# Step 0's last quad of row tiles searched as two pairs, with the first pair handed on in between

## The diff under test

The first three quads of step 0 and all of step 1 keep their order. Step 0's last quad (tiles 12 to 15) runs all four probes and `settle` for tiles 12 and 13; then these are kept, checked within the first probe of tiles 14 and 15, and released; then tiles 14 and 15 are searched, kept, checked and released. The check inside a probe stands before the probe's last pass, whatever its width. On GpSimd `z_first` of tiles 10 and 11 moves ahead of the last flag sum.

```diff
-                if 0 < k < NP - 2:
+                if 0 < k < NP - 1:
                     z_first(2 * k - 2)
                     z_first(2 * k - 1)
-            for t in range(NT - 6, NT):
+            for t in range(NT - G4, NT):
                 z_first(t)
...
-                    if meanwhile and len(passes) == 3:
+                    if meanwhile and len(passes) == n - 1:
                         meanwhile(passes[-1])
...
+            def last_quad_by_pairs():
+
+                T = NT - G4
+                k = T // 2 - 2
+                half = len(PROBES[0]) // 2
+                begin(T)
+                for h in range(2):
+                    keep_pair(0, k + h)
+                    probe_round(0, T, half * h, lambda latest: check_pair(0, k + h, latest), 2)
+                    release_pair(0, k + h)
+                    for n in range(half * h + 1, half * (h + 1)):
+                        probe_round(0, T, n, None, 2)
+                qk_low(1, 0, qk_banks[0])
+                qk_low(1, 1, qk_banks[1])
+                finish_search(0, T, 2)
+                dve.nop()
+                fresh()
+                keep_pair(0, k + 2)
+                probe_round(0, T + 2, 0, lambda latest: check_pair(0, k + 2, latest), 2)
+                release_pair(0, k + 2)
+                for n in range(1, len(PROBES[0])):
+                    probe_round(0, T + 2, n, None, 2)
+                    if n == 1:
+                        qk_low(1, 2, qk_banks[0])
+                finish_search(0, T + 2, 2)
+                dve.nop()
+                fresh()
+                keep_pair(0, k + 3)
+                inverse_sums()
+                check_pair(0, k + 3)
+                release_pair(0, k + 3)
+                qk_low(1, 3, qk_banks[1])
...
-                for q in range(1, NQ):
+                for q in range(1, NQ - 1 if s == 0 else NQ):
...
-                k = (S0 + NT) // 2 - 2
-                keep_pair(s, k)
-                keep_pair(s, k + 1)
                 if s == 0:
-                    inverse_sums()
-                    qk_low(1, 2, qk_banks[0])
-                    for h in range(2):
-                        check_pair(s, k + h)
-                        release_pair(s, k + h)
-                    qk_low(1, 3, qk_banks[1])
+                    last_quad_by_pairs()
```

More of the change, by code:

```diff
@@ L938, in begin, with probe_round @@
                 link(dve.tensor_copy(hi[:, C, 1], target[:, C]))
-            def probe_round(s, T, n, meanwhile=None):
-                C = parts(T, G4)[0]
+            def probe_round(s, T, n, meanwhile=None, width=G4):
+                C, B = parts(T, width)
                 if n == 0:
@@ L945, in probe_round, with finish_search @@
                 if PROBES[s][n] == "g":
-                    link(dve.tensor_tensor(cur[:, C, 0], lo[:, C, 0], step[:, :, n], ALU.mult))
+                    link(dve.tensor_tensor(cur[:, C, 0], lo[:, C, 0], step[:, B, n], ALU.mult))
                 else:
-                    interpolate(s, T, G4, main)
-                probe(T, G4, main, meanwhile)
-            def finish_search(s, T):
+                    interpolate(s, T, width, main)
+                probe(T, width, main, meanwhile)
+            def finish_search(s, T, width=G4):
                 if s == 0:
-                    interpolate(s, T, G4, main)
-                    near_end(T, G4, main)
-                    settle(cur, T, G4, main)
-                else:
-                    settle(hi, T, G4, main)
+                    interpolate(s, T, width, main)
+                    near_end(T, width, main)
+                    settle(cur, T, width, main)
+                else:
+                    settle(hi, T, width, main)
+            def last_quad_by_pairs():
[29 more added lines that the diff above has]
+                qk_low(1, 3, qk_banks[1])
             def keep_pair(s, k):
@@ L1056, in _ @@
                             row_max(T + G4 + 2 * h)
-                        elif s == 0 and h == 1:
-                            qk_low(1, 0, qk_banks[0])
-                            qk_low(1, 1, qk_banks[1])
                         for n in range(half * h + 1, half * (h + 1)):
@@ L1066, in _ @@
                     fresh()
-                k = (S0 + NT) // 2 - 2
-                keep_pair(s, k)
-                keep_pair(s, k + 1)
                 if s == 0:
-                    inverse_sums()
-                    qk_low(1, 2, qk_banks[0])
-                    for h in range(2):
-                        check_pair(s, k + h)
-                        release_pair(s, k + h)
-                    qk_low(1, 3, qk_banks[1])
-                else:
+                    last_quad_by_pairs()
+                else:
+                    k = (S0 + NT) // 2 - 2
+                    keep_pair(s, k)
+                    keep_pair(s, k + 1)
                     T = 2 * k
```

## What the kernel has to compute

```python
def _adj_from_feats(Xa, W1, W2, W3):
    logits = (Xa @ W1) @ W2 @ (Xa @ W3).T
    idx = jnp.argsort(-logits, axis=1)
    csum = jnp.cumsum(jax.nn.softmax(jnp.take_along_axis(logits, idx, axis=1), axis=1), axis=1)
    k_i = jnp.sum(csum < 0.9, axis=1) + 1
    ...
    return jax.nn.softmax(masked, axis=1)

for s in range(2):
    A = _adj_from_feats(Xa, W1, W2, W3)
    Xf, Xb, Xa = Rf @ Xf, Rb @ Xb, A @ Xa
    Z = Z + (Xf @ U1[s] + Xb @ U2[s] + Xa @ U3[s])
```

## Where the time went without the edit

| what | us |
| --- | --- |
| median of three runs (1708.24 to 1712.6) | 1710.61 |
| the profiled execution, its time | 1712.1 |
| the profiled execution, its span | 1710.3 |
| VectorE busy in the span | 1348.1 (79%) |
| TensorE busy in the span | 1176.3 (69%) |
| chain that ended last: VectorE, TensorE, issue | 54%, 24%, 11% |
| TensorE idle before tile 12's transposes at 510.34 | 24.19 |
| 498 to 509: TensorE busy, VectorE busy | 0.00, 10.19 |
| 509 to 562: TensorE busy, VectorE busy | 43.19, 1.42 |

### Profiler output for the unedited kernel

How to read it: one execution, slowest core, us unless ns; L and a number is a source line. 1 busy time by engine, 2 the same in 40 slices (tenths; PEclk the granted TensorE clock), 3 DMA queues, 4 the chain that set the end, 5 groups by cost and what they waited for, 6 DMA issues and landing times.

```text
span 1710.3 us, 13629 instructions
## 1 busy us (share of the span) xinstructions
PE 1176.3 (69%) x4548; PEld 816.5 (48%) x4548; DVE 1348.1 (79%) x2121; ACT 366.0 (21%) x1028; POOL 234.2 (14%) x140
## 2 busy tenths in 40 slices
PE   4789794893838899977782677322401729988887
PEld 2457573673627454434351444112301627777776
DVE  2698878777680599969899989989898566877776
ACT  3455342352212431001110201010100120111111
POOL 0000001001101102320102010010002210433320
PEclk9889897996979999988896888756755868999999
DMA  4022110111000102210101010200000000212211
GB/s 148 25 93 93 38 68 31 38 69 51 36 1 13 56 1 92 88 66 0 62 20 42 1 62 3 96 1 0 1 0 22 1 1 1 77 59 83 77 61 37
DMA packets 22566, 73.22 MB, mean 43 GB/s; under 512 B 2864, under 2 KB 10992, under 8 KB 16336
## 3 DMA queue, kind: packets, MB, share of 16 engines
q1 hardware_dynamic: 16192, 60.86, 10.0%
q10 hardware_dynamic: 4608, 6.29, 1.0%
q0 software_dynamic: 1680, 5.12, 0.9%
HBM read 63.87 MB, written 8.39 MB: 42 GB/s over the span
## 4 chain that ended last, share of the span: by engine, by line
DVE 54%; PE 24%; issue 11%; ACT 5%; POOL 3%; DVEq 1%; DMA 0%; ACTq 0%; POOLq 0%
PE pM L1185 21%; DVE junk L790 15%; DVE low L830 4%; DVE top L832 4%; DVE low L870 4%; DVE nmax L768 3%; DVE gz L1142 3%; DVE ew L1126 2%; DVE em L872 2%; DVE em L859 2%; PE pL L1185 2%; ACT ew L667 2%; DVE ew L1157 1%; DVE junk L871 1%; DVE junk L869 1%
## 5 line engine op out<-in xcount | busy, mean ns | idle before, releaser
L1293 PE MATMUL pM<-ident,em 128*128 128x128 f32 x448 | 67.3, 300 | 288.6 <-DVE dinv L1006 288.6
L790 DVE SCALAR_TENSOR_TENSOR junk<-ew,cur 128x2048 uint8<-128x2048 f32 x96 | 221.4, 2360 | 5.9 <-issue 5.1
L1185 PE MATMUL pM<-g,adjb 128*128 128x512 f32 x512 | 222.9, 592 | 0.5 <-ACT g L552 0.5
L1293 PEld LDWEIGHTS pM<-ident,em 128*128 128x128 f32 x448 | 58.7, 155 | 301.6 <-DVE dinv L1006 295.2
L1185 PEld LDWEIGHTS pM<-g,adjb 128*128 128x128 f32 x512 | 97.2, 190 | 120.2 <-issue 118.6
L1185 PE MATMUL pM<-r,emt 128*128 128x256 f32 x512 | 130.2, 411 | 11.1 <-ACT emt L520 11.1
L1185 PE MATMUL pM<-xc,adjb 128*128 128x257 f32 x512 | 128.5, 408 | 7.2 <-ACT ew L474 4.9
L1185 PE MATMUL pM<-xc,emt 128*128 128x256 f32 x512 | 121.4, 391 | 10.2 <-ACT emt L520 9.2
L1185 PE MATMUL pM<-g,em 128*128 128x257 f32 x512 | 115.5, 382 | 14.4 <-DVE em L1133 14.4
L1185 PE MATMUL pM<-r,adjb 128*128 128x258 f32 x512 | 115.7, 383 | 10.3 <-DVEq L1154 10.3
L1185 PEld LDWEIGHTS pM<-r,emt 128*128 128x128 f32 x512 | 104.1, 208 | 34.7 <-issue 7.8
(11 more groups left out here) (255 smaller groups left out, 1995.2 us busy)
## 6 DMA issues: line engine op xcount, KB each, us to landing
adjb<-in_adjt SPq DMA_DIRECT2D x48, 1024.0 KB, 4.9
pu_spill<-pub ACTq DMA_DIRECT2D x16, 256.0 KB, 2.6
pub<-pu_spill SPq DMA_DIRECT2D x16, 256.0 KB, 5.1
r<-in_x SPq DMA_DIRECT2D x1, 2048.0 KB, 8.5
z_spill<-aux POOLq DMA_DIRECT2D x16, 128.0 KB, 2.0
xc<-z_spill POOLq DMA_DIRECT2D x1, 2048.0 KB, 9.5
g<-in_x SPq DMA_DIRECT2D x1, 2048.0 KB, 10.7
out_x<-ew ACTq DMA_DIRECT2D x16, 128.0 KB, 1.7
```

The lines of the kernel that those rows point to most:

```text
L790: passes.append(mark(dve.scalar_tensor_tensor(like_ew(junk[:, t % 2, :], t), ew_of(t), cur[:, col(t), 0:1], ew_of(t), ALU.is_ge, ALU.mult, ...
L1185: return pe.matmul(out, lhs, rhs, start=(k == 0), stop=(k == n - 1))
L1293: ins = pe.transpose(pT[1 - c % 2][:, m * P:(m + 1) * P], columns(em_of(T), T, i), ident[:, :])
```

## On the chip

Run time went up by 0.6%.

The changed kernel takes 1722.22 us (median of 7 runs, 1715.68 to 1725.91) beside 1710.09 us for the kernel before (7 runs). The ratio is 1.006 with a 95% interval of 1.0047 to 1.0073: 10.3 us more, between 8.0 and 12.5. (The two medians by themselves differ by 12.1 us; the text goes by the ratio.)

A forecast was written before the change was run, and what follows sets the result against it. The prediction took the second pair's longer search, stalled by flag checks, to delay step 1: tile 14's product 17.2 us later plus 1.4 for its slower restart, 18.6 in all; 1710.6 + 18.6 = 1729 us, between 1721 and 1736.

The forecast's parts named there:

- Halving the early rounds brings nothing: Last quad of step 0: halved early rounds save no time, since the mask at 439.35 waits for TensorE.
- The first pair is kept only 14 us earlier, and its check stalls the second search: Step 0's end: first pair kept about 481.6 instead of 495.7; its check holds the second pair's probe, with one pass to hide it.
- 15.6 us from a pair's second mask to the pass behind its check: Flag checks in the last quad: 15.6 us after the mask at 439.35, and again from 484.0 to 499.6.
- From first mask to first product 21.9 us: Second pair's handover to TensorE: the old kernel's 21.9 us lag recurs, from mask at 536.8 to tile 14's product at 558.7.
- The restart costs 1.4 us: Tile 14's first product on TensorE: after idling again it takes 5.14 us rather than 3.69, 1.4 more.
- 18.6 were forecast: End of step 0: step 1 starts 18.6 us later, from tile 14's product 17.2 later and 1.4 more for that product.
- What follows is in order behind it: Step 1 onward: everything follows in order behind the later start, so all 18.6 us reach the end, giving 1729 us.
- Checks that answer without lag would give 1703 us: Faster outcome: about 10 us off the second probe's stall and 15 off the last handover; tile 14 starts near 534; faster: 0.04.

## Looking back

### Why the forecast overshot: step 0 was some 3 us over-sized, and step 1 gave 4.85 us back

**The main cause of the slowdown is the second pair's search, which starts only when the first pair is settled, while VectorE's idle time earlier in the quad goes unused.** The first pair's products did start earlier (501.66 us instead of 517.61), but the end hangs on the second pair: tile 14's product started at 553.27 instead of 541.52. With the first two probe rounds of the second pair put back into VectorE's early idle time, its search was 11.8 us shorter, and the time fell from 1.006 to 0.998 of the kernel before. With the first pair's check merely moved one probe later, so that less of it was waited for, the ratio fell to 1.0032, although TensorE still stopped twice and restarted as slowly (6.73 us): its stops do not set the end.

**Halving the early rounds brings nothing: right.** The mask that waits for TensorE was still ended by TensorE after 8.59 us of idle time, as before.

**The first pair is kept only 14 us earlier, and its check stalls the second search: right, the stall over-sized.** Counted from the first mask of the stretch the first pair was kept 15.2 us earlier. The forecast took 15.6 us from a pair's second mask to the pass behind its check, twice. Measured were 450.58 - 436.36 = 14.2 and 494.28 - 480.39 = 13.9, together 3.1 us less. GpSimd's flag sum took 0.49 us with VectorE idle beside it; it had taken 2.17 beside a pass, and took 2.25 again in the kernel whose check sits one probe later. The rest of the wait stayed: of the 14.2 us, 6.39 lie between the last flag and the start of the sum, and 4.05 between its end and the pass. The Trainium skill, GPSIMD Engine Reference, section 1 Specifications, says that GpSimd's SBUF interfaces are shared with VectorE and contend with instructions of two SBUF inputs. The trace agrees: the passes read two inputs, and the sum beside them took over four times as long.

**From first mask to first product 21.9 us: right.** It was 553.27 - 531.59 = 21.7.

**The restart costs 1.4 us: too small.** TensorE had idled 23.86 us at a granted clock of 0.50, and over the first product of tile 14 the clock was 0.55: it took 6.56 us, 2.9 over the 3.69 of a later one. The forecast had read its 5.14 us from one execution of the kernel before; the same product, in the kernel before with 61 one-element memsets in VectorE's idle time, took 6.72. So the 1.4 came from one favourable execution.

Together the profiled stretch, from the mask of tile 8 to the first row maximum of step 1, grew from 179.5 to 196.6 us, by 17.1 where 18.6 were forecast. Two kernels that differ from these only by memsets in VectorE's idle time give 581.86 - 386.59 = 195.3 for the changed one and 568.31 - 387.04 = 181.3 for the old one. With them taken in, the growth is (196.6 + 195.3) / 2 - (179.5 + 181.3) / 2 = 15.5, so the size was some 3 us too large.

**"What follows is in order behind it", all 18.6 us to the end: this step failed.** The order held, but not the durations. The forecast let step 1 take as long as before. But the change adds 61 instructions to VectorE's program ahead of step 1, and two flag checks of step 1 became cheaper by it: the idle time at them fell from 3.89 and 3.88 us to 1.58 and 1.34, 4.85 us in all. The kernel before with 61 idle-time memsets in that place showed the same 1.58 and 1.34 and was 4.1 us faster (ratio 0.9976); the changed kernel with its step 1 moved to 256 instructions behind the old place showed 3.92 and 3.66 and was 15.2 us slower than the kernel before. From the first row maximum of step 1 to the end of the span the two kernels with dear checks (near 3.9 us) took 1141.6 and 1141.5 us, the four with cheap ones 1136.7 to 1138.7. So 15.5 - 4.85 = 10.7 us remain, and 10.3 were measured; with 1.8 us between two executions of the old stretch, so close a match is partly chance. At equal placement the change itself costs more: 14.4 us for the changed kernel against the old one with 61 memsets (1.006 / 0.9976), or 15.2 us for the changed one moved on to 256 instructions against the old one (1.0089).

What differs between the two placements within the chip was seen only through idle rows. Besides those of the checks there is a pause of 1.10 us among the 61 memsets of the old kernel, which wait for no other engine, and one of 2.65 us at the same place of the program in the kernel with the wide early rounds. The Trainium skill, Runtime: NRT & Kernel Launch, section Instruction fetch mechanics, says that an engine's instructions come in blocks of 256 and that a taken branch to a target outside the blocks at hand waits for a fetch. The runs agree in that each check jumps over its repair code, that a move by 61 instructions changed the price of two checks (to 1.58 and 1.34 us), and that a move by 256 restored it (3.92 and 3.66 us). Which fetch was waited for, and why the other checks kept their price, no run here shows.

**Checks that answer without lag would give 1703 us: not tested.** The waits that this faster outcome wanted gone were there, 7.36 and 7.90 us inside the probes and 9.17 us before the last handover. No kernel here ran without them.

### What to carry to other kernels

Splitting a search so that a consumer starts earlier pays only if the second half's end does not move back: count the serial path to the last handover, with every round trip for a check that now has less work to hide behind. Look for idle time of the searching engine ahead of the split first, and put the shared rounds there. When a change alters the length of an engine's unrolled program, compare the branches far behind it in both traces: a few microseconds there can belong to where the code lies, and padding at an idle point tells them apart.

### What the runs showed of the hardware that was not expected

- At two checks of step 1 the same check, with no flag set, cost VectorE 3.9 or about 1.5 us, by nothing but how many instructions stood ahead of it (61 more: cheap; 256 more: dear again).
- GpSimd's flag sum over 128 partitions took 0.49 us beside an idle VectorE and 2.17 to 2.25 us beside its passes.
- A product of the same code, behind some 24 us without work on TensorE, took 5.14 us in one execution (granted clock 0.71 over it) and 6.72 us in another (0.54).
- Between two executions, stretches with the same code differed by 2.5 us before the change was reached (386.81 against 389.30 us at the same mask); the kernel before with moved code, equal to the kernel before up to there, was at 387.04 us.
